# A graph layer and an expert layer: transfers and constants ahead of the round loop, new tokens in memory of their own, early work in another order

### Which function is being tuned?

```python
h = layernorm(x)
H = einsum('rod,nd->rno', W_rel, h) + b_rel[:, None, :]        # 16 products of 625x512 by 512x512
agg = segment_sum(H[type, dst], src) + segment_sum(H[type + 8, src], dst)
x = x + relu(h @ W_self.T + b_self + agg)
h = layernorm(x)
logits = h @ router_w.T                                       # 16 experts, the best 2 with softmax weights
x = x + sum over experts e of weight[:, e] * ((silu(h @ gate_w[e]) * (h @ up_w[e])) @ down_w[e])
```

### What was edited?

- The loads of the edges, x and the biases, and the constants that GpSimd makes for sorting, turning and bias choice, move from the round into the block ahead of the loop.
- The new tokens x2 get memory of their own in place of x's, and x no longer lives beyond the round; the stores of x2 to the output move from the expert layer to the end of the round, tile by tile, and the round waits for them.
- The bias matmul is the last of a product's 13 instead of the first, and only the first product waits for the bias.
- VectorE, ScalarE and TensorE take the early steps in another order: bucket one-hots, norms, totals, ranks, turns and the split of the weights; the marks and carries of the sums move from products 6 to 10 to products 8 to 12.

```diff
@@ round, SyncE: -loads, +stores @@
-                sp.dma_start(edge[:], edges).then_inc(edge_loaded, 16)
-                sp.dma_start(x_sb[0:MAIN], x[0:MAIN]).then_inc(x_loaded, 16)
-                sp.dma_start(x_sb[MAIN:TP], x[MAIN:TP]).then_inc(x_loaded, 16)
                 w_load(0)
...
+                for t in range(T):
+                    sp.wait_ge(x2_ready, t + 1)
+                    sp.dma_start(out[t * TP:t * TP + MAIN], x2[0:MAIN, t]).then_inc(x2_stored, 16)
+                    sp.dma_start(out[t * TP + MAIN:(t + 1) * TP], x2[MAIN:TP, t]).then_inc(x2_stored, 16)
+                sp.wait_ge(x2_stored, 32 * T)
@@ round, VectorE @@
                 tiles()
-                buckets(0)
-                totals_of(0)
-                buckets(1)
+                buckets_of(0)
+                bucket_hots(0)
+                buckets_of(1)
                 dve.wait_ge(x_loaded, 32)
                 normal(0)
+                totals_of(0)
                 normal(1)
-                totals_of(1)
                 scales(0)
-                normal(2)
                 scales(1)
-                ranks(0)
-                scales(2)
+                bucket_hots(1)
                 low_columns(0)
                 for dc in range(KC):
                     w_rest(0, dc)
-                normal(3)
-                scales(3)
                 dve.wait_ge(bias_hi, 1)
                 v.tensor_tensor(bias_parts[LOW:LOW + BIASES], ...).then_inc(bias_ready, 1)
+                normal(2)
+                scales(2)
                 low_columns(1)
+                totals_of(1)
+                ranks(0)
+                normal(3)
+                scales(3)
+                low_columns(2)
                 normal(4)
                 scales(4)
-                low_columns(2)
                 told_of(0)
                 low_columns(3)
                 dve.wait_ge(ranks_taken, 1)
                 places(0)
-                low_columns(4)
                 for dc in range(KC):
                     w_rest(1, dc)
+                low_columns(4)
...
-                    if i == 1:
+                    if i == 3:
                         ranks(1)
...
-                    if i == 2:
+                    if i == 5:
                         ranks(2)
@@ round, TensorE @@
                     o = p_h[0:TP, i % 2]
-                    bias(o, j, True)
                     for dc in range(KC):
...
-                        n = m.matmul(o, xt_lo[:, dc, at], wt_hi_sb[:, j % 2, dc], start=False, stop=(dc == KC - 1))
-                    n.then_inc(h_full, 1)
+                        m.matmul(o, xt_lo[:, dc, at], wt_hi_sb[:, j % 2, dc], start=False, stop=False)
+                    if i == 0:
+                        pe.wait_ge(bias_ready, 1)
+                    bias(o, j, True).then_inc(h_full, 1)
...
                 ranks(0)
-                totals_of(1)
                 turn_x(0)
                 turn_x(1)
-                turn_x(2)
-                pe.wait_ge(bias_ready, 1)
-                pe.wait_ge(totals_ready, 2)
+                totals_of(1)
                 for i in range(PRODUCTS):
+                    if i == 1:
+                        pe.wait_ge(totals_ready, 2)
...
                     product(i)
-                    if i < 2:
-                        turn_x(3 + i)
-                    if i == 0:
+                    if i < 3:
+                        turn_x(2 + i)
+                    if i == 2:
                         ranks(1)
...
-                    if i == 1:
+                    if i == 4:
                         ranks(2)
@@ the block ahead of the loop @@
+                @block.sync
+                def _(sp):
+                    sp.dma_start(edge[:], edges).then_inc(edge_loaded, 16)
+                    sp.dma_start(x_sb[0:MAIN], x[0:MAIN]).then_inc(x_loaded, 16)
+                    sp.dma_start(x_sb[MAIN:TP], x[MAIN:TP]).then_inc(x_loaded, 16)
+                    sp.wait_ge(bias_cleared, 1)
+                    ... the four bias loads
+                @block.gpsimd
+                def _(pool):
+                    ... bias_f cleared, iota, ones, ident, before, ones16, select, big16
@@ expert layer, SyncE @@
                     reload("u", 1, 1)
-                    for part in (slice(0, MAIN), slice(MAIN, TP)):
-                        sp.dma_start(out_rows[part], x2[part]).then_inc(x2_stored, 16)
```

More of the change, by code:

```diff
@@ L85, in build @@
         ones = sb("ones", [P, P], F32)
-        x_sb = sb("x_sb", [TP, T, D], F32)
-        x2 = x_sb
         xn_whole = sb("xn_whole", [P, T, D], F32)
@@ L104, in build @@
         chain = {e: sem(f"{e}_chain") for e in ("dve", "act", "pool")}
-        nothing_carried = sem("nothing_carried")
+        consts_ready, bias_cleared = sem("consts_ready"), sem("bias_cleared")
+        x_loaded, edge_loaded, bias_loaded = sem("x_loaded"), sem("edge_loaded"), sem("bias_loaded")
         gathered = [sem(f"gathered{i}") for i in range(ROWS)]
         steps, pool_steps = sem("steps"), sem("pool_steps")
-        consts_ready, edge_consts, route_consts, spare_cleared = sem("consts_ready"), sem("edge_consts"), sem("route_consts"), sem("spare_cleared")
-        x_loaded, edge_loaded, small_loaded, gate_loaded = sem("x_loaded"), sem("edge_loaded"), sem("small_loaded"), sem("gate_loaded")
-        bias_loaded, bias_hi, bias_ready, self_ready = sem("bias_loaded"), sem("bias_hi"), sem("bias_ready"), sem("self_ready")
+        edge_consts, route_consts, spare_cleared = sem("edge_consts"), sem("route_consts"), sem("spare_cleared")
+        small_loaded, gate_loaded, x2_stored = sem("small_loaded"), sem("gate_loaded"), sem("x2_stored")
+        bias_hi, bias_ready, self_ready = sem("bias_hi"), sem("bias_ready"), sem("self_ready")
         var_ready, root_ready, scale_ready, ln_ready = sem("var_ready"), sem("root_ready"), sem("scale_ready"), sem("ln_ready")
@@ L126, in build @@
         round_sems = range(steps.num, logits_full.num + 1)
-        assert len(round_sems) == 49 + OUTS
+        assert len(round_sems) == 46 + OUTS
         ln2_stored, gap_ready, exp_ready = sem("ln2_stored"), sem("gap_ready"), sem("exp_ready")
@@ L144, in build @@
         y_copied, y_added, all_added = sem("y_copied"), sem("y_added"), sem("all_added")
-        x2_stored, out_rows_ready = sem("x2_stored"), sem("out_rows_ready")
+        out_rows_ready = sem("out_rows_ready")
         shares_ready, shares_stored = sem("shares_ready"), sem("shares_stored")
@@ L163, in build @@
             bias_parts = sb("bias_parts", [P, D], F32R, g)
+            x_sb = sb("x_sb", [TP, T, D], F32, g)
+            x2 = sb("x2", [TP, T, D], F32, g)
             carry = sb("carry", [TP, T, D], F32, g)
@@ L186, in build @@
             e_tile = sb("e_tile", [EP, 2, EC], F32, g)
-            e_in = sb("e_in", [EP, 2, EC], F32, g)
             e_first = sb("e_first", [EP, 2, EC], F32, g)
@@ L190, in build @@
             bucket = sb("bucket", [EP, 2, EC], F32, g)
+            e_in = bucket
             big16 = sb("big16", [EP, EP], F16, g)
@@ L322, in then @@
                     pool.wait_ge(pool_steps, done)
[L324 to L336, removed]
                 for n, (d, low, _, c) in enumerate(SPANS):
@@ L386, in tiles, with buckets_of @@
                     v.tensor_scalar(e_tile[:], e_tile[:], ROUND, None, ALU.subtract)
-                def buckets(d):
+                def buckets_of(d):
                     in_way = [n for n, s in enumerate(SPANS) if s[0] == d]
@@ L395, in buckets, with bucket_hots @@
                         then(v.scalar_tensor_tensor(bucket[:, d], e_past[:, n], float(T), below, ALU.mult, ALU.add))
-                    dve.wait_ge(edge_consts, 2)
+                def bucket_hots(d):
                     n_b = len(IN_WAY[d])
@@ L407, in told_of @@
                     told = (told0, told1)[d]
-                    dve.wait_ge(edge_consts, 3)
+                    dve.wait_ge(edge_consts, 1)
                     if d == 0:
@@ L451, in round_count @@
                 def round_count():
-                    dve.wait_ge(edge_consts, 4)
+                    dve.wait_ge(edge_consts, 2)
                     then(v.tensor_tensor(crow[:], crow[:], per_block[:, 0], ALU.mult))
@@ L559, in on_vector @@
                 places(0)
-                low_columns(4)
                 for dc in range(KC):
                     w_rest(1, dc)
-                dve.wait_ge(edge_consts, 5)
+                low_columns(4)
+                dve.wait_ge(edge_consts, 3)
                 for i in range(PRODUCTS):
@@ L657, in on_scalar @@
                 scaled(0)
-                first_root(2)
                 scaled(1)
@@ L662, in on_scalar @@
                     w_main(0, dc)
-                scaled(2)
-                turned_high(1)
-                first_root(3)
                 act.wait_ge(bias_loaded, 64)
                 s.copy(bias_parts[:], bias_f[:]).then_inc(bias_hi, 1)
+                turned_high(1)
+                first_root(2)
+                scaled(2)
```

(70 more changed lines are left out.)

### What did one profiled run look like?

The page is one execution under the profiler, slowest core; times in us unless marked ns, Lnnn a source line. Parts: engine busy times, 40 slices in busy tenths (PEclk is TensorE's granted clock), DMA queues, the critical chain, the costliest instruction groups (busy, mean ns, idle before and its releaser), DMA issues. The chain is left out here.

```text
span 791.3 us, 11271 instructions
## 1 busy us (share of the span) xinstructions
PE 725.0 (92%) x3303; PEld 568.2 (72%) x3303; DVE 631.3 (80%) x1284; ACT 452.3 (57%) x636; POOL 263.0 (33%) x263
## 2 busy tenths in 40 slices
PE   3689899899999999999979587999999999999994
PEld 2567677677777777777638566888888888888883
DVE  6647887899699866656778599998999999999880
ACT  2413225555355565545644446877887888887771
POOL 3000007772377777766774000111111111111101
PEclk9989999999999999999979797999999999999998
DMA  7024638885588888887864379988989999999942
GB/s 193 27 70 140 228 107 254 275 281 181 184 289 256 258 259 284 286 280 241 254 189 134 118 283 391 378 299 294 360 308 345 368 374 372 369 377 385 377 139 27
DMA packets 50527, 202.44 MB, mean 256 GB/s; under 512 B 8998, under 2 KB 9123, under 8 KB 35897
## 3 DMA queue, kind: packets, MB, share of 16 engines
q1 hardware_dynamic: 31558, 143.36, 48.9%
q0 software_dynamic: 18928, 58.60, 25.6%
HBM read 174.13 MB, written 27.80 MB: 255 GB/s over the span
## 5 line engine op out<-in xcount | busy, mean ns | idle before, releaser
L365 POOL DMA_INDIRECT rows_sb<-h_dram,row_of x190 | 213.5, 1124 | 202.6 <-DVE row_of L506 108.5
L516 DVE TENSOR_TENSOR rows_lo<-rows_sb,rows_hi 128x512 fp32r<-128x512 f32 x190 | 130.7, 688 | 37.9 <-ACT rows_hi L633 36.6
L752 PE MATMUL p_h<-wt_hi_sb,xt_hi 128*125 128x512 f32 x320 | 128.3, 401 | 0.0
L753 PE MATMUL p_h<-wt_lo_sb,xt_hi 128*125 128x512 f32 x320 | 128.0, 400 | 0.0
L754 PE MATMUL p_h<-wt_hi_sb,xt_lo 128*125 128x512 f32 x320 | 127.9, 400 | 0.0
L627 ACT COPY h_sb<-p_h 125x512 f32<-125x512 f32 x80 | 46.8, 585 | 134.3 <-PE p_h L754 134.3
L633 ACT CAST rows_hi<-rows_sb 128x512 fp32r<-128x512 f32 x190 | 107.3, 621 | 22.8 <-DMA rows_sb<-h_dram,row_of 21.9
L781 PE MATMUL p_sum<-rows_hi,seg_hot 128*125 128x512 f32 x190 | 82.6, 435 | 12.5 <-DVE rows_lo L516 10.7
L1066 POOL DMA_INDIRECT tokens<-token_dram,rows_of_tokens x16 | 15.8, 986 | 207.0 <-ACT rows_of_tokens L1279 164.0
L1099 DVE TENSOR_TENSOR g_lo_sb<-stage_gate,g_hi_sb 128x2048 fp32r<-128x2048 f32 x34 | 76.4, 2286 | 1.4 <-DVE later_tiles L1206 0.7
L466 DVE TENSOR_TENSOR wt_lo_sb<-w_nat,wt_hi_sb 128x512 fp32r<-128x512 f32 x64 | 43.7, 691 | 42.2 <-ACT wt_hi_sb L621 42.2
(11 more groups left out here) (248 smaller groups left out, 1408.1 us busy)
## 6 DMA issues: line engine op xcount, KB each, us to landing
stage_up<-in_L_ffn_up_w SPq DMA_DIRECT2D x32, 1024.0 KB, 6.5
stage_gate<-in_L_ffn_gate_w SPq DMA_DIRECT2D x30, 1024.0 KB, 7.9
stage_down<-in_L_ffn_down_w SPq DMA_DIRECT2D x30, 1024.0 KB, 7.2
h_dram<-h_sb SPq DMA_DIRECT2D x80, 224.0 KB
w_nat<-in_L_gnn_W_rel SPq DMA_DIRECT2D x16, 1024.0 KB, 8.5
rows_sb<-h_dram,row_of POOLq DMA_INDIRECT x190, 4.7
h_dram<-h_sb SPq DMA_DIRECT2D x80, 26.0 KB
stage_gate<-in_L_ffn_down_w SPq DMA_DIRECT2D x2, 1024.0 KB, 8.5
```

The source lines that it names most:

```text
L365: q.indirect_dma_start(rows_sb[:, b % ROWS], None, h_dram[0:1 + made(n) * TP], bass.IndirectOffsetOnAxis(ap=row_of[:, b:b + 1].bitcast(U32 ...
L516: v.tensor_tensor(rows_lo[:, b % PARTS], rows_sb[:, b % ROWS], rows_hi[:, b % PARTS].bitcast(F32), ALU.subtract).then_inc(part_lo, 1)
L752: m.matmul(o, xt_hi[:, dc, at], wt_hi_sb[:, j % 2, dc], start=False, stop=False)
L753: m.matmul(o, xt_hi[:, dc, at], wt_lo_sb[:, j % 2, dc], start=False, stop=False)
```

### How long did it take before?

| | us |
|---|---|
| median of 3 runs | 789.5 (788.76 to 794.03) |
| the profiled execution: its own time | 793.03 |
| the profiled execution: span of the profile | 791.3 |
| TensorE busy | 725.0 (92%) |
| VectorE busy | 631.3 (80%) |
| ScalarE busy | 452.3 (57%) |
| GpSimd busy | 263.0 (33%) |

### What was predicted before the run?

Bound at the round's start by a relay of edge list, VectorE and TensorE's first product, from about 60 us by TensorE alone. Three terms sum to 14 us, less 0.5 to 1 us for the store: 776 us, range 771 to 783.

### Faster or slower?

The kernel now needs 1.6% less time.

The changed kernel takes 778.65 us (median of 4 runs, 777.81 to 779.25) beside 790.84 us for the kernel before on the same chip (4 runs). The ratio is 0.9842 with a 95% interval of 0.9803 to 0.988: faster by 1.2 to 2.0%, about 12 us. The profiled execution took 778.41 us by its own time; its span is 776.4 us, against 791.3 for the span before.

The account below looks back on a forecast made before the run.

Parts of the forecast that it names:

- Nothing later is timed from the start, so an early gain reaches the end: Whole kernel: nothing later is timed from the program's start, so what the first products gain should reach the end.
- TensorE alone sets the pace from about 60 us on: After the early relay: TensorE alone bounds the kernel, busy 196.43 of 200 us between 160 and 360 us.
- Earlier loads, 2.7 us: Ahead of the round loop: edges and x requested earlier, edges landing at about 5.1 us, a gain of 2.7 us.
- The bias last in a product, 4.3 us: First product on TensorE: begins once the first quarter of the weights is split, about 21.0 instead of 25.37: 4.3 us.
- Norm and first rank reduction behind the first product, 2 us: Early steps: moving the third tile's norm and first rank reduction later gains an estimated 2 us more.
- The rank wait, 5 us: TensorE before the last rank matmuls: 5.60 us idle and slow running after; spreading rank work wins 5 us back.
- The last store at the round's end, 0.5 to 1 us against: Round's end: it waits for the last store of new tokens, mostly hidden by last-tile work; costs 0.5 to 1 us.
- The other side, that the transfers of x hold the first products: Early products: x and weight transfers, not work order, hold them; no gain, last store fully on the path, about 795 us.

### Why was the prediction right?

The prediction was a gain of 14 us less 0.5 to 1 us, and it came to about 12 us by the medians (778.65 against 790.84 us) and 14.9 us between the two profiled spans. The main cause is one step: the last rank matmuls of the sorting moved on TensorE from behind the second product to behind the fifth. With that move alone the kernel before took 783.84 us instead of 789.9, ratio 0.9894; with these matmuls put ahead of the fourth product, and nothing else, the changed kernel took 785.22 us instead of 778.65. That is about half of the gain by the medians; the rest comes from the earlier loads and the other moves of the order.

Why the step pays: these matmuls need the result of a VectorE reduction, and VectorE has the last tile's turn and the split of the second relation's weights ahead of it in its queue. Before, TensorE came to them early and stood still for 5.60 us. These are the rows of the kernel before, VectorE's split and reduction, and then the third and the fourth product:

```profile
38.57 2.50 DVE L466 TENSOR_TENSOR wt_lo_sb<-w_nat,wt_hi_sb 128x512 fp32r<-128x512 f32 x4 [0.25 <-ACT wt_hi_sb L621]
40.98 1.48 DVE L448 TENSOR_REDUCE place_in<-p_sum 125x85 f32<-125x1275 f32 x1
...
43.78 0.77 PE L739 MATMUL p_h<-bias_parts,select 128*125 128x512 f32 x1
...
48.44 0.39 PE L739 MATMUL p_h<-bias_parts,select 128*125 128x512 f32 x1
```

VectorE wasn't short of time there: ahead of this it had itself stood idle for 3.08 us, for ScalarE's part of the last tile's turn. In the changed kernel its reduction is over at 38.2 us, in the kernel before at 42.5, and 2.9 us of that is the earlier start. The reduction takes as long as before (1.47 and 1.48 us), but TensorE makes products in the meantime and meets no wait.

Point by point. "The mark" is the start of ScalarE's copy of the 21st product, behind all of the early work; it is at 116.72 us in the kernel before and at 101.99 in the changed one.

- *Nothing later is timed from the start, so an early gain reaches the end.* Right. Of 14.9 us between the spans, 14.7 are there at the mark; from there to the end both kernels need 674 us, and the six variants that were timed 672 to 676. That TensorE alone sets the pace from about 60 us on is true only later: in the kernel before it still waits 1.83 us for VectorE at 94 us and 1.71 at 143 us.
- *Earlier loads, 2.7 us.* Right. With the loads ahead and the old order the mark came 2.5 us earlier and the kernel took 788.25 us, ratio 0.9957. With the loads put back into the round and the new order kept the mark came 3.9 us later than in the changed kernel, with edges that happened to land 0.65 us late.
- *The bias last in a product, 4.3 us.* This term was too large. The first product did start earlier by that much and more (18.49 instead of 25.37 us, all causes together), but its start isn't what sets the third and fourth. With the bias first again, the first product started 1.9 us later (the split of the bias had itself moved forward), the fourth 0.95 us later and the mark 0.8; by up to 0.5 us more each if x's earlier arrival in that run is taken off. The time was no higher (776.48 against 778.65 us). The failed step is "it can begin when the first quarter of the weights is split": true of the first product, but it was taken as a gain of the path, while later products wait for more: in the changed kernel the third stands idle for 0.47 us until VectorE has split its turned tile.
- *Norm and first rank reduction behind the first product, 2 us.* Not tested by itself. The whole new order without the loads brought the mark to 105.89 us, the late ranks alone to 107.88: 2.0 us for all the rest of the order, the bias included. With the loads ahead and the last ranks early the rest of the order is worth 5.8 us (108.38 with it, 114.22 without, with the last ranks one product apart). The pieces don't simply add.
- *The rank wait, 5 us.* The mechanism was right and the size too small. The move alone brought the mark from 116.72 to 107.88, 8.8 us earlier (6.1 us in the medians, 8.4 by the ratio); undone in the changed kernel it cost 6.4 us there. The rows give the parts of the first number: the wait of 5.60 us; the rank matmuls themselves, 1.27 us from 42.51 to 43.78, which were ahead of the third product and now run in 0.62 us behind the fifth; and the slow third product, 4.66 us from 43.78 to the fourth's start at 48.44 where 3.10 are needed at full clock. These make 7.8 us; the last 1.0 arises between the sixth product and the mark and wasn't followed up.
- *The last store at the round's end, 0.5 to 1 us against.* No such cost showed: with the stores put back into the expert layer the kernel took 778.89 us.
- *The other side, that the transfers of x hold the first products.* True in part: in the changed kernel VectorE waits 2.85 us for x, which it didn't in the kernel before. The order paid nevertheless.

So at the mark the bias term was too large by 3.0 to 3.5 us and the rank term too small by 1.4 to 3.8, and they largely cancelled. The mechanism was right; that the sum came so close is in part luck.

The slow clock is what the rank term left out: the prediction saw the slow rank matmuls, but put the whole at 5 us, less than the idle time alone. Windows of the kernel before around the wait (length, PE busy, PEclk, DMA share, GB/s):

```profile
30.00:37.00 7.00, 6.92 (x46) 1.00 0.13 39
37.00:42.00 5.00, 0.00 (x0) 0.84 0.17 51
42.00:47.00 5.00, 4.49 (x15) 0.50 0.00 0
47.00:52.00 5.00, 5.00 (x23) 0.98 0.17 51
```

TensorE was busy at a granted clock of 1.00, stood idle, and then worked for about 4.5 us at 0.50, the lower of its two levels (1.2 GHz), before the clock came back. With the ranks moved, the clock of the kernel before was 1.00 throughout 36 to 45 us. The Trainium skill has the same order of events ("TensorE: Matmul & The Clock Gate", section "Loop structure matters more than you think"): a long wait between matmuls lowers the clock, and the next ones run slow. This trace agrees, with 0.50 behind the 5.60 us of idle.

### What carries over to other kernels?

When an in-order engine waits for the result of another engine's queue, look for work of its own that can stand in front of the wait: here two lines moved, and neither engine was made faster. Price such a wait with what follows it, the stretch at the lower clock, and not with its idle time alone: here 5.60 us of idle were worth 8.8. An earlier start of the first item of a chain is worth only what the later items can use; here about half of it reached the fourth. Ask of each term which later wait it shortens.

### What did the runs show of the hardware?

x took as long to arrive with a free start as without one. In the changed kernel its loads are issued at 1.24 and 1.63 us, 3 us ahead of the first load of weights (4.20 us), and VectorE waits for it until 11.60: 10.4 us from the first issue. With the loads in the round and the weights 0.8 us behind them it was 10.3 us (4.61 to 14.86). In the changed kernel the DMA engines were busy throughout from 4 to 12 us (a share of 1.04 and 0.95), and two loads of weights of 1 MB each had been issued at 4.20 us. The Trainium skill says ("DMA: Bandwidth & Descriptors", section "Issuing engines are not separate DMA queues") that transfers started by ScalarE, SyncE or GpSimd run on the same 16 engines and interleave; whether the weights held x up, no run here shows.

Equal waits left TensorE at different clocks. Each of the eight traces has a wait of 1.83 us for VectorE in front of list matmuls, between 79 and 95 us. Behind five of them matmuls of 512 columns soon start 0.43 us apart, the spacing of the lower clock, and behind three they stay at 0.23. The changed kernel (a granted clock of 0.62 from 79.50 to 84 us) and the same kernel with its stores late (1.00 from 79.28 to 84) are on different sides. So the length of the one idle spell doesn't decide it; what does, these runs don't show.

It happens again at the first gathered blocks, where TensorE waits for VectorE. A window of the changed kernel:

```profile
115.00:120.00 5.00, 5.00 (x17) 3.93 (x16) 5.00 (x17) 1.96 (x5) 4.09 (x4) 0.70 0.72 206
```

and of the same kernel with the bias first:

```profile
115.00:120.00 5.00, 5.00 (x22) 4.01 (x23) 4.97 (x17) 3.52 (x8) 4.09 (x4) 1.00 0.72 222
```

The first runs at 0.70, with 17 matmuls in 5 us instead of 22, behind 2.02 us of idle; the second had 1.59 us. From the 21st to the 31st product the changed kernel took 48.4 us, the other 44.1, and 1.9 us of that difference are left at the end of the span. This may be why the bias first cost no time in these runs; no run tests it.
